# Pairwise convolution sums, conditioning rows in PSUM, and a reordered attention and tail in an adaLN transformer block

## The edit

Token pairs share their convolution work: for an even and an odd output token, four sums of neighbouring tokens (named DIRECT0, DIRECT2, PLUS, MINUS) go through four weight tiles instead of three taps each. The sums are made by TensorE, which multiplies each block of normalised rows by a constant matrix `pair_sums` of 0, 1 and -1 where it transposed before; GpSimd builds that matrix at the start, and the causal mask later. VectorE makes the summed weights (tap 0 + tap 2 - tap 1, and tap 0 + tap 2 + tap 1) from each tile when it has landed. The outputs are put together again by one ScalarE and four VectorE operations per third (q, k, v). The silu row stays in PSUM bank 7, where the dot products read it. The scores of unit 0 come ahead of the value products, with other banks. The projection's bias is a row gated by GpSimd and added to the residual there, no longer a product. The tail is in another order: transposes 6 and 7 together, both halves of the last head outputs in one loop, `project(1)` ahead of the transposes of block 0, some GpSimd work on VectorE.

```diff
+        u_minus, u_sum = views(q_area, (DT, 3 * W), (3 * W,))
+        ht, = views(k_area, (DT, 4, P))
...
-            return bank[t % 4] if t < 8 else bank[2 + t % 4]
-        V_BANK = [6, 7, 6, 7]
+            return bank[(0, 2, 0, 2, 4, 2, 2, 4)[j] + m]
+        V_BANK, SILU_BANK = [6, 4, 5, 6], 7
+        DIRECT0, DIRECT2, PLUS, MINUS = range(4)
+        SUM_COLUMN = {DIRECT0: 0, MINUS: 1, PLUS: 2, DIRECT2: 3}
+        def conv_part(m, i):
+            return bank[4 + m][:, i * P:(i + 1) * P]
...
+            def pair_entries(view, token, sign):
+                nc.gpsimd.affine_select(out=view, in_=view, compare_op=ALU.not_equal, fill=sign, base=-token,
+                                        pattern=[[-2, view.shape[1]]], channel_multiplier=1).then_inc(pair_step, 1)
+            def sum_columns(kind):
+                return pair_sums[:, 1 + SUM_COLUMN[kind]::4] if kind != DIRECT2 else pair_sums[:, 0::4]
+            pool.wait_ge(pair_step, 2)
+            pair_entries(sum_columns(DIRECT0), -1, 1.0)
+            pair_entries(sum_columns(MINUS), 0, -1.0)
...
             def edges(d):
-                pool.wait_ge(h_done, d + 1)
-                e = h[:, d, 0:NT + 2:NT + 1]
-                nc.gpsimd.tensor_tensor(e, e, vec[:, V_EDGE:V_EDGE + 2], ALU.mult).then_inc(edge_done, 1)
+                pool.wait_ge(dot_done[SHIFT1], d + 1)
+                if d == 0:
+                    pool.wait_ge(edge_step, 2)
+                nc.gpsimd.tensor_scalar(edge_t[:, d, :], edge_c[:, :], modc[:, SHIFT1, d:d + 1], None, ALU.mult).then_inc(edge_step, 1)
+                pool.wait_ge(edge_step, d + 3)
+                pool.wait_ge(ht_done, 3 * d + 1)
+                e = ht[:, d, DIRECT0:DIRECT2 + 1, :].rearrange("p a i -> p (a i)")[:, 0:2 * P:2 * P - 1]
+                nc.gpsimd.tensor_tensor(e, e, edge_t[:, d, :], ALU.add).then_inc(edge_done, 1)
...
+            def gate_bias():
+                pool.wait_ge(pb_in, 16)
+                nc.gpsimd.tensor_tensor(pb_rows[:, :], ga_rows[:, :], pb_rows[:, :], ALU.mult).then_inc(pbg_done, 1)
+            def residual_bias(b):
+                pool.wait_ge(pbg_done, 1)
+                nc.gpsimd.tensor_tensor(xr[:, b, :], xr[:, b, :], pb_rows[:, :], ALU.add).then_inc(xb_done, 1)
...
-            for w in range(2, 2 * UNITS - 1):
-                normalise(w)
+            normalise(2)
+            normalise(3)
+            gate_bias()
+            normalise(4)
+            normalise(5)
+            residual_bias(0)
+            normalise(6)
+            pool.wait_ge(last_norm_done, 1)
+            residual_bias(1)
             ffn_weights(0)
             ffn_weights(1)
             rsqrt(var2, rstd2, 1, slice(TB + 1, TB + 2))
             ffn_weights(2)
             ffn_weights(3)
+            h2_low(0)
             rsqrt(var2, rstd2, 2, slice(TB + 2, TB + 3))
-            for b, e in ((0, 0), (0, 1), (1, 0)):
-                h2_low(b, e)
-            gated_out()
-            pool.wait_ge(gy_done, 2)
-            ns = HALVES[0]
-            nc.gpsimd.tensor_tensor(xr[:, 1, ns], gy[:, 1, ns], xr[:, 1, ns], ALU.add).then_inc(out1_ready[0], 1)
+            h2_low(1)
...
+                sums, scale = bank[d][:, :].rearrange("p (i a) -> p a i", a=4), scale1[:, d:d + 1]
+                nc.scalar.activation(ht[:, d, DIRECT0:DIRECT2 + 1, :], sums[:, 0:4:3, :], ACT.Identity, scale=scale).then_inc(ht_done, 1)
+                nc.scalar.activation(ht[:, d, MINUS, :], sums[:, SUM_COLUMN[MINUS], :], ACT.Identity, scale=scale).then_inc(ht_done, 1)
                 act.wait_ge(dot_done[SHIFT1], d + 1)
-                nc.scalar.activation(h[:, d, :], bank[d][:, 0:NT + 2], ACT.Identity,
-                                     bias=modc[:, SHIFT1, d:d + 1], scale=scale1[:, d:d + 1]).then_inc(h_done, 1)
+                nc.scalar.activation(ht[:, d, PLUS, :], sums[:, SUM_COLUMN[PLUS], :], ACT.Identity, bias=modc[:, SHIFT1, d:d + 1],
+                                     scale=scale).then_inc(ht_done, 1)
...
+            def conv_plus(m):
                 act.wait_ge(conv_ready, m + 1)
-                nc.scalar.activation(c[:, m, :], bank[4 + m][:, 0:NT], ACT.Identity,
-                                     bias=vec[:, V_CB + m:V_CB + m + 1]).then_inc(c_done[m], 1)
+                nc.scalar.activation(plus_c[:, m, :], conv_part(m, PLUS), ACT.Identity, bias=vec[:, V_CB + m:V_CB + m + 1],
+                                     scale=0.5).then_inc(plus_done, 1)
...
+            queries(4)
+            queries(5)
+            exponentials(0)
             values(0)
+            values(1)
+            values(2)
+            exponentials(1)
+            queries(6)
+            values(3)
+            queries(7)
             act.wait_ge(ga_ready, 1)
             nc.scalar.copy(ga_rows[:, :], bank[GA_BANK][:, :]).then_inc(ga_done, 1)
-            queries(4)
-            exponentials(0)
-            queries(5)
-            exponentials(1)
-            queries(6)
-            queries(7)
-            values(1)
-            values(2)
             exponentials(2)
             exponentials(3)
-            values(3)
             exponentials(4)
+            outputs(0, 0)
             exponentials(5)
...
-            def dot(part, d, weights):
-                nc.vector.scalar_tensor_tensor(out=weights, in0=weights, scalar=1.0, in1=silu_row[:, :], op0=ALU.mult,
+            def dot(part, d, weights, times=1.0):
+                nc.vector.scalar_tensor_tensor(out=weights, in0=weights, scalar=times, in1=bank[SILU_BANK][:, :], op0=ALU.mult,
                                                op1=ALU.mult, accum_out=modc[:, part, d:d + 1]).then_inc(dot_done[part], 1)
...
+            def conv_weights(d):
+                dve.wait_ge(cw_in[d], 16)
+                nc.vector.tensor_tensor(u_sum, cw[:, d, 0, :], cw[:, d, 2, :], ALU.add).then_inc(u_step, 1)
+                dve.wait_ge(u_step, d + 1)
+                nc.vector.tensor_tensor(u_minus[:, d, :], u_sum, cw[:, d, 1, :], ALU.subtract).then_inc(u_done, 1)
+                nc.vector.tensor_tensor(cw[:, d, 1, :], u_sum, cw[:, d, 1, :], ALU.add).then_inc(u_done, 1)
...
             def conv_out(m):
-                dve.wait_ge(conv_ready, m + 1)
-                nc.vector.tensor_scalar(c[:, m, :], bank[4 + m][:, 0:NT], vec[:, V_CB + m:V_CB + m + 1], None, ALU.add).then_inc(c_done[m], 1)
+                dve.wait_ge(plus_done, m + 1)
+                for n, half in enumerate((0.5, -0.5)):
+                    nc.vector.scalar_tensor_tensor(out=half_c[:, m, n, :], in0=conv_part(m, MINUS), scalar=half, in1=plus_c[:, m, :],
+                                                   op0=ALU.mult, op1=ALU.add).then_inc(c_step, 1)
+                for n, (part, op) in enumerate(((DIRECT0, ALU.add), (DIRECT2, ALU.subtract))):
+                    dve.wait_ge(c_step, 2 * m + n + 1)
+                    nc.vector.tensor_tensor(c[:, m, n:NT:2], half_c[:, m, n, :], conv_part(m, part), op).then_inc(c_done[m], 1)
...
+            for m in range(3):
+                conv_out(m)
+            keys(0)
+            keys(2)
             late_dot(GATE1, 0)
...
             prob_columns(6)
             scale_ffn()
-            late_dot(GATE2, 1)
             residual(0)
             norm2_variance(0)
+            late_dot(GATE2, 3)
             norm2(0)
-            late_dot(GATE2, 2)
-            late_dot(GATE2, 3)
-            gate(GATE2, 1)
             residual(1)
             norm2_variance(1)
+            gate(GATE2, 1)
             norm2(1)
+            h2_low(0)
             for e in range(2):
                 dve.wait_ge(t2v_ready, e + 1)
                 norm2_columns(range(e * DT // 2, (e + 1) * DT // 2))
-            h2_low()
-            gated(0, 0, HALVES[0])
-            last_add(0, 0, HALVES[0], out0_ready)
+            h2_low(1)
+            gated(0, 0, COLUMN_PARTS[0][0])
+            last_add(0, 0, COLUMN_PARTS[0][0], out0_ready)
             for n, ns in enumerate(HALVES):
                 gated(1, n, ns)
-            last_add(1, 1, HALVES[1], out1_ready[1])
+                last_add(1, n, ns, out1_ready[n])
...
+            def pair_sums_of(b, d):
+                cols, sums = (slice(0, 2 * P + 1), slice(1, 2 * P + 2)) if b == 0 else (slice(2 * P - 1, 4 * P), slice(0, 2 * P + 1))
+                return nc.tensor.matmul(bank[d][:, cols], xn[:, b, blk(d)], pair_sums[:, sums], start=b == 0, stop=b == TB - 1,
+                                        skip_group_check=True)
+            pe.wait_ge(pair_step, 12)
             pe.wait_ge(xn1_done, 1)
-            for b in range(TB):
-                if b == TB - 1:
-                    keep_clock(2, bank[4])
-                    pe.wait_ge(xn1_done, TB)
-                for d in range(DT):
-                    nc.tensor.transpose(bank[d][:, 1 + b * P:1 + (b + 1) * P], xn[:, b, blk(d)], ident[:, :])
-                    if b == TB - 1:
-                        if d == 0:
-                            pe.wait_ge(xh_done, 1)
```

(193 more changed lines are left out.)

158 lines of the change are left out of this document (83 added, 75 removed).

## The program it belongs to

```python
mod = (_silu(c) @ wmod).reshape(2, 6, 1, -1)           # c (2,512), wmod (512,3072)
sa, ca, ga, sb, cb, gb = mod[:, 0], ..., mod[:, 5]
ga = (2 * (ga >= 0) - 1) * maximum(abs(ga), 0.25)       # gb likewise
h = layernorm(x) * (1 + ca) + sa                        # x (2,1024,512) f32
# attention of h
z = conv1d(h, conv_w, 'SAME') + conv_b                  # 3 taps, 512 -> 3*128
q, k, v = split(z, 3)                                   # in blocks of 128 tokens
qh = q @ wq + bq; kh = k @ wk + bk; vh = v @ wv + bv    # 16 heads of 64
p = softmax(where(causal, (qh / 8) @ kh.T, -1e9))       # within a block of 128
a = ((p @ vh) @ wo + bo) @ proj_w + proj_b              # -> 128 -> 512
x = x + ga * a
h = layernorm(x) * (1 + cb) + sb
return x + gb * float16(h @ (weight * scales).T)        # weight (512,512) f16
```

## Where the time went without the edit

| | us |
|---|---|
| time, median of 2 runs | 85.06 (84.74 to 85.38) |
| the profiled execution's own time | 84.85 |
| its span, slowest core | 83.0 |
| TensorE matmul busy | 75.6 (91%) |
| VectorE busy | 47.9 (58%) |
| ScalarE busy | 36.6 (44%) |
| GpSimd busy | 22.8 (28%) |
| HBM read | 12.61 MB |

### One profiled run, no edit

The page is one execution under the profiler, slowest core; times in us unless marked ns, Lnnn a source line. Parts: engine busy times, 40 slices in busy tenths (PEclk is TensorE's granted clock), DMA queues, the critical chain, the costliest instruction groups (busy, mean ns, idle before and its releaser), DMA issues.

```text
span 83.0 us, 1239 instructions; the slowest of 8 cores (82.3 to 83.0 us)
## 1 busy us (share of the span) xinstructions
PE 75.6 (91%) x417; PEld 56.8 (68%) x417; DVE 47.9 (58%) x130; ACT 36.6 (44%) x119; POOL 22.8 (28%) x41
## 2 busy tenths in 40 slices
PE   4978699999999999999999999999999999979900
PEld 1334368888888888568665758789976998738900
DVE  1076636517002325967847878786629786869680
ACT  1482322020200246427992496959420235757410
POOL 6407200000100000000036755554002670093650
PEclk9999999888888888888888888888888888888885
DMA  1879999999999999999740000000000000000033
GB/s 18 267 131 312 321 294 335 338 333 338 361 333 322 333 351 349 342 331 300 199 180 0 0 0 8 0 0 0 0 0 8 0 0 0 0 0 0 0 126 126
DMA packets 3609, 13.20 MB, mean 159 GB/s; under 512 B 530, under 2 KB 786, under 8 KB 3092
## 3 DMA queue, kind: packets, MB, share of 16 engines
q1 hardware_dynamic: 3312, 12.98, 48.6%
q10 hardware_dynamic: 292, 0.15, 0.6%
HBM read 12.61 MB, written 0.52 MB: 158 GB/s over the span
## 4 chain that ended last, share of the span: by engine, by line
PE 68%; DVE 9%; issue 8%; POOL 6%; DMA 4%; ACT 1%; POOLq 0%
PE bank L743 22%; PE bank L787 10%; PE bank L816 6%; PE bank L829 5%; PE bank L799 5%; PE bank L834 4%; DMA vec<-vecs 4%; POOL rstd L260 4%; PE bank L913 3%; PE bank L872 3%; PE bank L811 3%; POOL wT L316 2%; DVE w L564 1%; PE bank L734 1%; PE bank L880 1%
## 5 line engine op out<-in xcount | busy, mean ns | idle before, releaser
L743 PE MATMUL bank<-h,cw 128*128 128x256 f32 x72 | 18.3, 423 | 0.0
L743 PEld LDWEIGHTS bank<-h,cw 128*128 128x128 f32 x72 | 15.4, 214 | 2.8 <-issue 0.2
L291 POOL TENSOR_TENSOR mod_area<-mod_area,row_inv 128x512 f32<-128x512 f32 x7 | 7.6, 1092 | 27.5 <-DVE row_inv L572 27.3
L503 DVE SCALAR_TENSOR_TENSOR late_w<-late_w,silu_row 128x512 f32<-128x512 f32 x16 | 11.2, 714 | 5.8 <-DMA late_w<-mod_late 5.8
L399 ACT ACTIVATE mod_area<-bank,neg_max 128x128 f32<-128x128 f32 x32 | 11.3, 382 | 3.5 <-DVE neg_max L568 3.5
L787 PE MATMUL bank<-c,w_qkv 128*128 128x256 f32 x32 | 8.9, 437 | 0.0
L718 PE MATMUL bank<-zeros 128*128 128x512 bf16 x23 | 7.7, 476 | 1.2 <-DVE zeros L516 1.2
L503 DVE SCALAR_TENSOR_TENSOR mod_area<-mod_area,silu_row 128x512 f32<-128x512 f32 x8 | 5.5, 687 | 5.3 <-DMA mod_area<-mod 5.3
L787 PEld LDWEIGHTS bank<-c,w_qkv 128*128 128x128 f32 x32 | 7.0, 222 | 1.7 <-issue 0.6
L399 ACT ACTIVATION_READ_ACCUMULATOR mod_area<-bank,neg_max 128x1 f32 x32 | 7.1, 221 | 0.0
L579 DVE COPY mod_area<-bank 128x512 f32<-128x512 f32 x7 | 4.8, 681 | 3.2 <-PE bank L829 3.2
(11 more groups left out here) (100 smaller groups left out, 108.9 us busy)
## 6 DMA issues: line engine op xcount, KB each, us to landing
late_w<-mod_late SPq DMA_DIRECT2D x4, 1024.0 KB, 22.7
cw<-conv_w SPq DMA_DIRECT2D x4, 576.0 KB, 12.2
mod_area<-mod SPq DMA_DIRECT2D x4, 512.0 KB, 10.8
w_qkv<-wqkv SPq DMA_DIRECT2D x3, 512.0 KB, 16.5
xr<-x SPq DMA_DIRECT2D x2, 256.0 KB, 3.7
wo_w<-wo SPq DMA_DIRECT2D x1, 512.0 KB, 24.3
w<-ffn_w SPq DMA_DIRECT2D x1, 512.0 KB, 24.5
scales<-ffn_s SPq DMA_DIRECT2D x1, 512.0 KB, 24.5
```

Source lines behind the costliest of these rows:

```text
L291: nc.gpsimd.tensor_tensor(p, p, row_inv[:, w, :].unsqueeze(2).to_broadcast((P, HB, P)), ALU.mult).then_inc(norm_done, 1)
L503: nc.vector.scalar_tensor_tensor(out=weights, in0=weights, scalar=1.0, in1=silu_row[:, :], op0=ALU.mult, op1=ALU.mult, accum_out=modc[:, p ...
L743: return nc.tensor.matmul(bank[4 + m][:, 0:NT], cw[:, d, t, m * W:(m + 1) * W], h[:, d, t:t + NT], start=d == 0 and t == 1, stop=d == DT - ...
```

## A guess before measuring

The prediction took TensorE to bound the kernel up to about 62 us, with late weights setting the new convolution's end. 85.06 - 4 (convolution stage) - 0 (middle) - 2.5 (tail) = 78.6 us, range 76.2 to 81.6.

## Timing with the edit

Faster: a run takes 10.8% less time than it did.

The changed kernel takes 80.81 us, the median of 13 runs (75.53 to 82.57), against 84.9 us for the kernel before (10 runs, 84.73 to 85.38). In most of its runs one or more pairs of cores fell to a granted clock of 0.81 and set the time; the comparison uses the runs in which none did, 75.5 to 76.1 us: ratio 0.8924, 95% interval 0.8876 to 0.8972, about 75.8 us. The forecast was 78.6 us, 76.2 to 81.6.

A forecast was written before the change was run, and what follows sets the result against it.

The forecast's parts named there:

- TensorE's pace: Convolution on TensorE: 48 products of 128 columns, each a pair of instructions at 0.134 us, so 12.9 us.
- The removed work: Whole kernel: 4 us gained by the earlier start of the projections and 2.5 us in the tail.
- The convolution stage: Start to projections: last weights at 21.0, convolution ends near 24.3 instead of 30.1, projections start at 26; 4 us gained.
- the recombination: After the convolution: new serial ScalarE and VectorE operations, about 1.5 us ahead of the first query tile, more before key tiles.
- three weight operations: VectorE, after the last convolution weights land: two weight sums in three operations, about 1.7 us.
- The middle: Between convolution stage and tail: bias product saved, about as much given back to new waits for PSUM banks; sum 0.
- The bias product: In the middle: this product goes, saving 1.07 us.
- The tail: End of the kernel: project(1) from 69.84 to about 67 beyond the shift, about 1 taken back, 0.5 gained; sum 2.5 us.
- joined head outputs: In the tail: two halves of the last head outputs run together instead of one after the other at 1.27 us each.
- missing bias product: In the tail: the second bias product goes, saving 1.1 us.
- moved transposes: In the tail: project(1) no longer follows the first transposes, saving 0.6 us.
- The rival: VectorE falls behind, projections start at 30, bank waits cost 3 us in the middle: 85 us; within 2% had chance 0.05.

## Looking back

### Why the prediction was right or wrong

**What made the kernel faster.** Two things. At one and the same clock the changed kernel is about 4 us shorter; and TensorE's clock, which fell to 0.81 at 15.3 to 15.7 us on every core of the profile before, mostly stays at 1.0 now, worth nearly 6 us more. In spans of cores (medians over timed runs; it is not recorded whether the changed kernel's chip was the same): before 82.9 us at 0.81, changed 78.7 us at 0.81 and 72.9 us at 1.0, so 82.9 - 72.9 = 4.2 + 5.8. At full clock the gap is about the same: the few cores that kept the clock in the kernel before took 76.8 us, 3.9 us more than 72.9. The new time of 75.8 us belongs to runs in which all eight cores kept the clock, 3 of 14 executions; where a pair of neighbouring cores fell, the kernel took 79.3 to 82.6 us.

**The step that failed: TensorE's pace.** The forecast priced the new convolution at the pace of the clock at 0.81 (0.134 us for a 128-column instruction), left all that follows at that pace, and had no term for the clock, neither in the sum nor among the rivals. Measured was 0.112 us at full clock, and the missing term was 5.8 us. The removed work was forecast too large in turn: 6.5 us, where the median core at 0.81 gained 4.2. That 78.6 us came out only 2.8 us above the measured 75.8 is two errors of opposite sign, and luck.

**What keeps the clock.** It is the pairwise convolution stage, pair sums ahead included, shown on one chip by counting pairs of cores (0 and 1, 2 and 3, and so on; a pair kept the clock when both had a mean of 0.965 or more). With three taps 8 of 52 pairs kept it in the kernel before and 6 of 24 with the wide convolution put back into the changed kernel; with the pairwise stage added to the kernel before 12 of 20 did. Two obvious reasons within the stage fell on that chip. Shorter instructions: each old product split in two kept 2 of 40. Less work: the pairwise convolution with 24 products more, as many columns as before, kept 16 of 24. On a second chip, where the kernel before kept 4 of 28, plain tokens and taps in place of the sums still kept 9 of 24, so the clock can stay without summed operands, though whether these help stays open. What points to the work ahead of the convolution is that on this second chip the changed kernel with the old wide convolution, and the eight pair-sum products put ahead of it, kept 12 of 24. That is not shown: the same kernel without the products ahead ran on the first chip only, and 6 against 12 of 24 can be chance. The control with zeros ahead ran on a third chip whose clock behaves otherwise, so it also stays open whether it is the real operands ahead that matter, or that the convolution starts about 2 us later.

In the profiled execution of the changed kernel cores 0 and 1 fell, and cores 2 and 3 of the same die stayed at 0.99 to 1.0. The Trainium skill, "TensorE: Matmul & The Clock Gate", section "Seeing it yourself", describes a peak-current limiter that takes a whole die to 13/16 of the clock when three or more of its cores run dense matmuls. By that, the level agrees (0.81 on every fallen core), but the unit here is a pair and not the die.

**The convolution stage: 4.0 us on the profiled core as forecast, less on the median one, and for another reason.** Forecast: the last weights land at 21.0, are summed on VectorE by 22.7, six products follow, the projections effectively start at 26. Measured on the profiled core: the last sum ended at 22.6, the recombination put 1.45 us between the convolution and the projections (forecast 1.5), and these began at 26.17 instead of 30.14. But TensorE never waited for the weights. It ran from the pair sums on without a gap and was the limit itself: the convolution started at 13.55 instead of 12.01, because the pair sums, which the forecast did not price, are eight products of 257 columns where there were transposes. By the forecast's own price the work on TensorE was the limit too: 12.9 us from the old start at 12.01 end at 24.9, later than the 24.3 that it took from the weights. (Its 1.7 us for the three weight operations does not follow from 0.48 us for 256 elements, which gives 2.2 for 384; measured were 1.6.)

The 4.0 us hold only for cores whose full clock comes early at the start. On core 2 of the same execution it came at about 10.7 us, the convolution began at 15.8 us and the span was 73.8 us; on core 3 it began at 13.7 and the span was 72.2. With the three-tap products split in two such cores began about 1 us later than the others. This would explain why the median core at 0.81 takes 78.7 us and the profiled one 77.5; one fallen pair of the changed kernel is traced, so it is not shown. Two other measures of the stage at 0.81 are smaller as well: added alone to the kernel before it gave 2.1 us (80.8 against 82.9), and the changed kernel gained 2.4 us by it over the wide convolution (78.7 against 81.1, perhaps on different chips).

**The middle: forecast 0, measured 1.2 us lost.** The bias product did go (1.07 us). Against it, four transposes of probabilities (0.6 us) moved ahead of the first output projection, which only takes them from the tail; and TensorE, never idle between the first query product and that projection before, stood idle for 1.0 us: 0.3 us behind a key copy that follows four dot products on VectorE, 0.7 us for transposed probabilities. The rest, some 0.7 us by subtraction, lies in products that ran a little further apart; why is open.

**The tail: forecast 2.5 us, measured 2.7 us.** From the first output projection to the end it is 18.7 us, before 21.4. The joined head outputs and the missing bias product were read rightly (1.2 us each): the second output projection follows the first after 5.1 us, before 8.2. The 0.6 us of moved transposes is part of that gain and was paid in the middle. After the second projection 0.4 us was lost. Middle and tail together gave 1.5 us where 2.5 were forecast; with the wide convolution put back the kernel kept 1.8 us (81.1 against 82.9 at 0.81).

**The rival** that VectorE falls behind and the projections start at 30 us did not come about: its last weight sum was done two microseconds before the convolution's end.

### What to carry to other kernels

When a profile shows a granted clock of 0.81 over a bound TensorE, price the change at both levels and give the clock a term and a chance of its own: here it was worth 5.8 us against 4.2 us for the removed work. Read every core, not only the slowest one, and compare cores at the same clock; count how many hold it before and after. A chain that runs over other engines does not mean that TensorE stands still: here 3.8 us of such a chain cost it 0.3 us. Work moved onto TensorE near the start is paid at the clock it has there, which may still be the lower one: the first eight pair-sum instructions took 1.73 us on one core and 2.93 us on another.

### What the runs showed of the hardware

- The clock falls for pairs of cores together. In the profiled executions of the two chips where it then stayed low, and of the changed kernel, the two cores of a fallen pair fell within 0.3 us of each other; in the kernel before at 15.3 to 15.7 us, 3.6 to 4.3 us after the convolution's start. In one execution with the wide convolution put back, a pair did not fall to 0.81. One of its cores (mean 0.945) was granted 0.50 from 11.3 to 18.1 us, after it had stood idle ahead of its convolution, and its partner stayed at 0.997. The first convolution row of the former:

```profile
13.01 18.30 PE L754 MATMUL bank<-k_area,cw 128*128 128x256 f32 x72 [2.40 <-ACT k_area L369]
```

- What keeps a clock early does not keep it for good: with the pairwise convolution and the old attention order two pairs fell at 39 us, in the second half of the query and key products.
- Chips differ: the same kernel before took 84.8 to 85.4 us (medians) on most and 79.3 us on one. Profiles of two other kernels on that one show the clock back after 7 to 15 us.
- At the start TensorE runs at its lower level on some cores until 10 to 11 us, on others until about 6 us. Four 512-column products of zeros, ahead of the pair sums, took 1.71 us on core 2 of the changed kernel and 0.86 us on core 0. The pair sums that follow on core 2, whose row answers to the 1.73 us of core 0:

```profile
8.29 2.93 PE bank L805 x8
```

  The granted clock in the rows says nothing of it (1.00 on both), the durations do. All eight cores begin with eight such products at the slow pace (3.5 to 3.6 us) and run at the fast one later. The Trainium skill, "TensorE: Matmul & The Clock Gate", section "What's actually happening", says that the resting state is the low clock and that activity releases it; by that, the trace agrees in the low start and the rise under load. These cores had run the same dummy products, and only the moment of the rise differed.
